# An attention block with an fp8 product on one core: one-stream prologue, rounding in the pair phases, w2 product in the output stage

**Trace summary.** One profiled execution on the slowest core, in us unless ns is written; L12 is line 12 of the kernel. 1 busy time (PEld: TensorE's weight loads), 2 busy tenths in 40 slices (PEclk: granted clock), 3 DMA queues, 4 the chain that ended last, 5 costly groups with the idle time before them and its releaser, 6 DMA issues.

```text
span 2745.5 us, 43799 instructions
## 1 busy us (share of the span) xinstructions
PE 2343.4 (85%) x17973; PEld 1281.9 (47%) x17985; DVE 1399.6 (51%) x2613; ACT 1007.0 (37%) x1641; POOL 572.4 (21%) x396
## 2 busy tenths in 40 slices
PE   2253886999999989899999989899999999999879
PEld 1242342555555434455555434455555445555544
DVE  6743343566664135566664145566664123666641
ACT  1141121455553012455553012555553003555540
POOL 5571243111111226111111226110111200111002
PEclk8556998999999999999999999999999999999989
DMA  7468431212233552112233552112234440211112
GB/s 279 144 220 313 150 111 43 82 51 67 78 115 112 190 207 90 55 51 66 82 112 126 178 207 89 55 51 66 82 112 146 162 152 12 66 51 52 55 66 96
DMA packets 143689, 305.12 MB, mean 111 GB/s; under 512 B 18028, under 2 KB 67204, under 8 KB 143492
## 3 DMA queue, kind: packets, MB, share of 16 engines
q1 hardware_dynamic: 143492, 302.33, 33.8%
HBM read 174.08 MB, written 77.59 MB: 92 GB/s over the span
## 4 chain that ended last, share of the span: by engine, by line
PE 63%; DVE 14%; POOL 7%; DMA 7%; SPq 3%; issue 3%; ACT 2%; POOLq 0%; ACTq 0%; DVEq 0%
PE long L647 36%; PE work L696 5%; PE scores L727 4%; PE scores L725 4%; PE long L659 3%; DVE p_region L1073 3%; DVE max_parts L1050 3%; PE pv L751 2%; PE pv L753 2%; PE pv L749 2%; POOL p_region L1125 2%; POOL ot_region L1124 2%; POOL p_region L1129 2%; DMA x_split<-wo_region 2%; DVE qk_rows L1042 2%
## 5 line engine op out<-in xcount | busy, mean ns | idle before, releaser
L647 PE MATMUL long<-xs_region,wqk_region 128*128 128x512 f16 x3072 | 759.2, 385 | 0.0
L1050 DVE TENSOR_REDUCE max_parts<-work 128x1 f32<-128x512 f32 (+3 forms) x768 | 408.5, 554 | 489.0 <-PE work L696 301.2
L878 ACT ACTIVATE p_region<-scores,scalars 128x512 f16<-128x512 f32 x576 | 395.4, 686 | 519.5 <-PE scores L730 335.5
L647 PEld LDWEIGHTS long<-xs_region,wqk_region 128*128 128x128 f16 x3072 | 294.3, 99 | 332.8 <-issue 23.1
L1161 POOL TENSOR_TENSOR qk_stage<-qk_rows,qk_stage 128x512 f16<-128x512 f32 x128 | 147.9, 1155 | 1392.5 <-ACT qk_stage L857 1392.5
L1073 DVE TENSOR_TENSOR p_region<-scores,p_region 128x512 f16<-128x512 f32 x576 | 392.1, 681 | 36.6 <-ACT scores L879 36.6
L879 ACT ACTIVATE scores<-scores,scalars 128x512 f32<-128x512 f32 x576 | 376.5, 654 | 0.0
L696 PE MATMUL work<-stack_region 128*128 128x128 f16 (+1 forms) x528 | 163.2, 337 | 82.9 <-DVE ot_region L1089 47.8
L749 PE MATMUL pv<-v_region,p_region 128*128 128x65 f16 x2304 | 229.2, 194 | 3.1 <-DVE o_rows L1082 3.1
L751 PE MATMUL pv<-v_region,p_region 128*128 128x64 f16 x2304 | 229.4, 196 | 0.0
L753 PE MATMUL pv<-v_region,p_region 128*128 128x65 f16 x2304 | 228.8, 193 | 0.0
(11 more groups left out here) (140 smaller groups left out, 2980.9 us busy)
## 6 DMA issues: line engine op xcount, KB each, us to landing
wqk_region<-w_split SPq DMA_DIRECT2D x64, 512.0 KB, 4.4
stack_region<-qk_stage SPq DMA_DIRECT2D x176, 128.0 KB, 2.4
w_split<-wo_region SPq DMA_DIRECT2D x32, 512.0 KB, 2.9
wo_region<-w_split SPq DMA_DIRECT2D x8, 2048.0 KB, 9.9
xs_region<-x_split SPq DMA_DIRECT2D x8, 2048.0 KB, 8.5
v_region<-ffn_part SPq DMA_DIRECT2D x64, 256.0 KB, 3.3
out_dram<-v_region SPq DMA_DIRECT2D x64, 256.0 KB, 2.1
ot_region<-in_L_attn_x_dram SPq DMA_DIRECT2D x24, 512.0 KB, 4.9
```

The lines of the kernel that those rows point to most:

```text
L647: ins = pe.matmul(bank[:, :], stationary(a, k), moving(b, k), start=(k == 0 and i == 0), stop=(k == n - 1 and i == 2))
L878: act.activation(P[:, u, 0, :], ST[n % 3][:, :], ACT.Exp, scale=s_("e_s"))
L1050: ins = v.tensor_reduce(m_part[:, h, qt, k // CH:k // CH + 1], WK[n % 2][:, off:off + w], AX.X, ALU.max)
```

**Timings so far.**

| | before |
|---|---|
| time, median of 3 | 2751.04 us (2747.73 to 2751.98) |
| profiled execution: its own time, its span | 2747.74 us, 2745.5 us |
| mean granted TensorE clock | 0.927 |
| PE busy | 2343.4 us (85%) |
| DVE busy | 1399.6 us (51%) |
| ACT busy | 1007.0 us (37%) |
| POOL busy | 572.4 us (21%) |
| HBM read, written | 174.08 MB, 77.59 MB |

**Computes.**

```python
# x: (4, 1024, 1024) fp32; W_qkv (3072, 1024), W_out (1024, 1024), input2 (1024, 1024); 16 heads of 64
xn = layernorm(x)
q, k, v = split(xn @ W_qkv.T + b_qkv)                     # to heads
attn = softmax(causal(q @ k.T * 64 ** -0.5)) @ v
ffn = ((fp8(xn * scale) / scale) @ (fp8(input2 * scale1) / scale1))   # e4m3 rounding
out = x + attn @ W_out.T + b_out + ffn
```

**Modification.** The prologue's separate loops go, and its steps become entries of PROG (`first_values`). The value weights come first: their largest magnitude is taken and they are split in place, and the value products start while the other 24 weight tiles are still to be split. For these a row's squared norm (a ScalarE pass with a sum) takes the place of the largest magnitude. The first batch's x and value weights and the first two pairs' weights stay on chip rather than going through DRAM. The next batch's first x tiles are loaded and prepared in the same stretch.

The fp8 rounding of x moves from the prologue and the value stages into the pair phases (`beside`): GpSimd sums the transposed hi and lo parts of one tile per pair phase, ScalarE scales, VectorE makes the rounding constant (two passes), GpSimd rounds (four passes), and the tile is stored, already transposed; the TensorE transposes of the rounded x go. In the first batch's phases the eight w2 tiles are rounded the same way.

The w2 product no longer has a stage. In the first three batches each of its units follows the output unit three places before (LAG) and is added into the same row in SBUF; in the last batch its 16 units go into the last two pair phases. The DRAM buffer for its result goes. The value stages of later batches keep normalising and splitting x, at other places. `ot` uses the long banks but for the last half of a batch.

```diff
+def beside(b, p):
+    if b == 0:
+        put(0, ("w2l", 0))
+        put(2, ("wy", 0))
+        put(3, ("wm", 0))
+    for gap in range(3 * NT):
+        t, part = divmod(gap, 3)
+        s = 2 * NU * (gap // 4) + 4 * (gap % 4 + 1)
+        if part == 0:
+            put(s, ("qs", b, t), *[("wr", t)] * (b == 0))
+            put(s + 2, ("qy", b, t))
+            put(s + 3, ("qm", b, t))
+        elif part == 1:
+            put(s, ("qr", b, t), *[("wd", t)] * (b == 0))
...
+        else:
+            put(s, ("qd", b, t))
+            put(s + 2, ("qw", b, t))
...
 def phase(g):
+    if b == B - 1 and p >= 6:
+        for n in range(OUT_UNITS):
+            s = 10 + 26 * n // OUT_UNITS
+            if s // (2 * NU) == p - 6:
+                fillers.setdefault(s % (2 * NU), []).append(("ffn", b, n))
...
+def first_values():
+    out = [("rv", i) for i in range(NT)] + [("xs", 0), ("g1",), ("xf", 0), ("sq", 0), ("sq", 1), ("xs", 1), ("g1s",),
+                                           ("xf", 1), ("sq", 2), ("sv", 0), ("sv", 1), ("xs", 2), ("sv", 2), ("sv", 3),
+                                           ("wvs", 0), ("xf", 2), ("sq", 3)]
...
+    for i in range(2 * NT + 1):
+        c, t = divmod(i, NT)
...
+        if i < 2 * NT:
+            out.append(("v", 0, t, c))
+        if i < 5:
+            out += [("xs", i + 3), ("xf", i + 3)]
+        out += [("sq", j) for j in range(*sq.get(i, (0, 0)))]
...
+        if i == 5:
+            out += [("g2",), ("sv", 4), ("sv", 5)]
+        if i == 6:
+            out += [("sv", 6), ("sv", 7), ("wvs", 1), ("g2s",), ("kb", 0), ("kb", 1)]
+        if i >= 9:
+            g, n = divmod(i - 9, 4)
+            out += [("proj", g, n, s) for s in range(SEGS)] + proj_tail(g, n)
+        for j in range(*split.get(i, (0, 0))):
+            out += [("w", j), ("wst", j)]
...
+        if 13 <= i < 16:
+            out += [("max", 0, j // NU, j % NU) for j in range(6 * (i - 13), 6 * (i - 13) + 6)]
...
 def outputs(b):
-    out += [("dl", b), ("outp", b, 0, 0), ("pv", g, 1, 1), ("dl2", b)] + [("mt", g + 1, 1), ("ml", g + 1, 1)] * more
-    out += [("outp", b, 0, 1), ("pvo", g, 1, 1), ("ot", g, 1), ("otl", g, 1)]
...
+    for n in range(OUT_UNITS):
+        out.append(("out", b, n))
+        if n == 0:
+            out.append(("pv", g, 1, 1))
...
+        elif n >= LAG:
+            out += [("ffn", b, n - LAG), ("ost", b, n - LAG)]
...
 def whole():
-    out = ffn(0) + values(0)
+    out = first_values()
     for b in range(B):
         for p in range(PAIRS):
             out += phase(PAIRS * b + p)
         out += outputs(b)
         if b + 1 < B:
-            out += ffn(b + 1) + values(b + 1)
+            out += values(b + 1)
...
+                elif kind == "sq":
+                    act.activation(ost[:, :, :].rearrange("p t n -> p (t n)"), four[where][j % 4], ACT.Square,
+                                   accum_out=s_("squares", NS)[:, j:j + 1]).then_inc(sq_done, 1)
...
+                elif kind == "qs":
+                    hi, lo = (xs[:, t, l, :, :].rearrange("p k f -> p (k f)") for l in range(2))
+                    g.tensor_tensor(qy, hi, lo, ALU.add).then_inc(q_sum, 1)
+                elif kind == "qr":
+                    me.step(g.tensor_tensor(qy, qy, qm, ALU.add))
+                    me.step(g.tensor_tensor(qy, qy, qm, ALU.subtract))
+                elif kind == "qd":
+                    me.step(g.tensor_scalar(qm, qy, 2.0 ** 119 * 1.125, 0.0, ALU.mult, ALU.mult))
+                    g.tensor_tensor(q_out[t % 2], qy, qm, ALU.add).then_inc(q_done, 1)
```

More of the change, by code:

```diff
@@ L38 @@
 SEGS = 4
-W_ORDER = [NT * m + i for m in (2, 1, 0, 3) for i in range(NT)]
-W2_EVERY = 3
+SPLIT = [(m, p) for p in range(PAIRS) for m in (1, 0)] + [(3, i) for i in range(NT)]
+NS = len(SPLIT)
+W_AT = {1: 0, 0: 1, 3: 2}
 SHIFT = 32768.0
@@ L58, in proj_tail, with put @@
     return [("pe", g, n), ("ph", g, n), ("stk", g, n)]
+def beside(b, p):
+    out = {}
+    def put(s, *items):
+        out.setdefault(s, []).extend(items)
+    if b == 0:
[11 more added lines that the diff above has]
+            put(s, ("qr", b, t), *[("wd", t)] * (b == 0))
+            if b == 0:
+                put(s + 3, ("ww", t), *[("w2l", t + 1)] * (t + 1 < NT))
+        else:
+            put(s, ("qd", b, t))
+            put(s + 2, ("qw", b, t))
+            if b == 0 and t + 1 < NT:
+                put(s + 2, ("wy", t + 1))
+                put(s + 3, ("wm", t + 1))
+    return {s - 2 * NU * p: out[s] for s in out if 2 * NU * p <= s < 2 * NU * (p + 1)}
 def phase(g):
     b, p = divmod(g, PAIRS)
+    more = beside(b, p)
+    fillers = {}
+    if b == B - 1 and p >= 6:
[3 more added lines that the diff above has]
+                fillers.setdefault(s % (2 * NU), []).append(("ffn", b, n))
     out = []
@@ L70, in phase @@
             out.append(("wl", g + 3))
-        if s == 0 and p == 6:
+        if s == 3 and p == 6:
             out.append(("wo0", b))
@@ L74, in phase @@
             out.append(("xsl", b + 1, s // 16))
+        if s == 0 and p == 6 and b == B - 1:
+            out += [("w2q", b), ("bl", b)] + [("yl", b, n) for n in range(OUT_UNITS)]
+        if s == 4 and p == 6 and b == B - 1:
+            out += [("xql", b, 0), ("xql", b, 1)] + [("yb", b, n) for n in range(OUT_UNITS)]
         if s == NU:
@@ L94, in phase @@
                 out.append(("proj", g + 2, s // 4, s % 4))
+        if s == 16 and p == 7 and b + 1 < B:
+            out.append(("w2q", b))
+        out += more.get(s, []) + fillers.get(s, [])
         if s == 1 and p > 0:
@@ L118, in values @@
 def values(b):
     out = []
+    at = {1 + 7 * j // 4: (b + 1) * NT + j for j in range(NT)} if b + 1 < B else {}
     for i in range(2 * NT):
@@ L125, in values @@
         out.append(("v", b, t, c))
[L126 to L156, removed]
-    return out
[L160 to L170, removed]
+        if i == 0 and at:
+            out += [("xl", (b + 1) * NT), ("xl", (b + 1) * NT + 1)]
+        if i - 1 in at:
+            k = at[i - 1]
+            out += [("xf", k), ("xsw", k)]
+            if k % NT + 2 < NT:
+                out.append(("xl", k + 2))
+        if i in at:
+            out.append(("xs", at[i]))
+    return out
 def outputs(b):
@@ L176, in outputs @@
     out = [("lo", g, 1, NU - 1)] + [("mneg", g + 1, 1)] * more
-    out += [("dl", b), ("outp", b, 0, 0), ("pv", g, 1, 1), ("dl2", b)] + [("mt", g + 1, 1), ("ml", g + 1, 1)] * more
-    out += [("outp", b, 0, 1), ("pvo", g, 1, 1), ("ot", g, 1), ("otl", g, 1)]
[L179 to L183, removed]
-    return out
+    if more:
+        out += [("bl", b)] + [("yl", b, n) for n in range(4)] + [("yb", b, n) for n in range(4)]
+    for n in range(OUT_UNITS):
+        out.append(("out", b, n))
+        if n == 0:
+            out.append(("pv", g, 1, 1))
+            if more:
+                out += [("mt", g + 1, 1), ("ml", g + 1, 1), ("xql", b, 0), ("yl", b, 4), ("yl", b, 5), ("xql", b, 1)]
+                out += [("yl", b, 6), ("yl", b, 7)] + [("yb", b, i) for i in range(4, 8)]
+            out += [("pvo", g, 1, 1), ("wo1", b)]
+        if n == 1:
+            out += [("ot", g, 1), ("otl", g, 1)]
+        if not more:
+            out.append(("ost", b, n))
+        elif n >= LAG:
+            out += [("ffn", b, n - LAG), ("ost", b, n - LAG)]
+            if n - LAG + 8 < OUT_UNITS:
+                out += [("yl", b, n - LAG + 8), ("yb", b, n - LAG + 8)]
+        if more and n % NT == NT - 1:
+            out.append(("wv", b + 1, n // NT))
+    if more:
+        for n in range(OUT_UNITS - LAG, OUT_UNITS):
+            out += [("ffn", b, n), ("ost", b, n)]
+        out += [("wl", g + 3), ("wl", g + 4)]
+    return out
+OUT_UNITS = 2 * NT
+LAG = 3
 def whole():
-    out = ffn(0) + values(0)
+    out = first_values()
     for b in range(B):
@@ L202, in numbered, with short_bank, long_banks @@
     return {key: n for n, key in enumerate(dict.fromkeys(keys))}
[L206 to L219, removed]
+def short_bank(x):
+    return (x[0] in ("max", "mt") or x[0] == "ffn" and x[1] < B - 1
+            or x[0] == "ot" and x[1] % PAIRS == PAIRS - 1 and x[2] == 1)
+def long_banks():
+    bank, before, count, now, projecting = {}, {}, [0, 0], 1, False
+    for x in PROG:
+        key = x[:3] if x[0] == "proj" else x
+        if x[0] not in ("proj", "out", "v", "ffn", "ot") or short_bank(x) or key in bank:
+            projecting = projecting and not (x[0] == "proj" and x[3] == SEGS - 1)
+            continue
+        if x[0] == "ot":
+            bank[key] = 1 - now if projecting else now
+        else:
+            now = 1 - now
+            bank[key] = now
+            projecting = x[0] == "proj"
+        before[key] = count[bank[key]]
+        count[bank[key]] += 1
+    return bank, before
+WRK = numbered(x for x in PROG if short_bank(x))
+ACC_BANK, ACC_BEFORE = long_banks()
+ACC = numbered(x[:3] if x[0] == "proj" else x for x in PROG
```

(158 more changed lines are left out.)

888 lines of the change are left out of this document (419 added, 469 removed).

**Outcome.** Faster: a run takes 7.4% less time than it did.

The kernel now takes 2545.38 us (2542.48 to 2548.92), against 2749.39 us for the kernel before on the same chips: a ratio of 0.9258, 95% interval 0.9241 to 0.9275, 204 us less. The profiled execution took 2542.48 us, its span is 2540.7 us. The kernel before took 2745.90 us beside the first four experiments and 2746.67 us beside the last two, so a difference of 4 us between kernels that were run apart says nothing.

What follows compares the result with a forecast made beforehand. Before the first pair phase, a chain of short steps was taken as the bound, with no engine near full. Savings of 178 + 35 + 5 - 20 = 198 us gave 2553 us, expected between 2500 and 2620.

Steps and rivals of the forecast that it cites:

- 38 us until the first value product: Prologue: value products start once half the value weights is split and the first x tile normalised, put at 38 us.
- 188 us of products, transposes and row maxima: TensorE before the first score: 24 products 128 us, 48 tile transposes 50 us, row maxima about 10 us.
- 60 us of waits: Before the first score: 60 us added for ScalarE-VectorE handovers and the wait on squared norms, which need all weights loaded.
- the w2 product is only moved, at 31 us: First w2 product: not saved but moved, 128 matmuls taking 31 us, so 178 of 209 us remain.
- The 35 us for the later batches' lost gaps and transposes: Later batches: losing the gap ahead of the w2 product and the transposes of rounded x saves 35 us together.
- The 5 us for filling waits with the last w2 product: Last phases: merging the last w2 product into their waits gives 5 us.
- The 20 us for the rounding in the phases: Pair phases: 40 tiles of two VectorE and four GpSimd steps cost perhaps 20 us.
- the prediction's slow case: Pair phases: GpSimd's added work doubles VectorE's time, adding 238 us, about 2790 us; chance of a slower kernel 0.04.

Runs made afterwards that it cites:

- the first four experiments: Kernel after, changed singly: products after all splits 2554.25 us; ot transposes' old steps and banks 2620.91; x statistics ahead of value product 2508.38; w2 not rounded 2527.25.
- the last two: Kernel after with ot transposes at new steps in the work banks, 2558.06 us; kernel before without fp8 rounding, 2706.01 us.

**Why the prediction of 2553 us was near, and which steps of it missed.**

The prediction was 2553 us for a measured 2545, but two of its steps missed by about 75 us each and in opposite directions, so it is luck that it came so near. Measured, the gain of 204 us has three large parts: the first score product 133.5 us earlier, as the w2 stage ahead of it went and the value stage lost most of its idle time (read from the traces), 75 us from moving the attention rows' transposes (shown by a run), and 53.5 us in the stretches between the batches' pair phases; longer phases took some of it back.

**The first score product.** The prediction put it at 285 us: 38 us until the first value product, 188 us of products, transposes and row maxima, 60 us of waits. It came at 360.2 us, and this is the step that failed: the first value product started at 50.9 us, TensorE was busy 212 us from there (the granted clock was 0.75 over the first six products and 0.81 after them, while 188 us had been added up at the full clock), and it idled 97 us instead of 60. A run showed one source: with the statistics of five x tiles issued ahead of the value product instead of behind it, the waits of 4.86 us per step went, the clock over the first six products rose to 0.96, and the kernel took 2508 us, 37 less.

**Where the earlier first score comes from.** It is 133.5 us earlier than before, the largest part of the gain. It isn't the overlap of products and splits: with all products put behind all splits the first score came at 360.2 us as well and the kernel took 9 us more. Nor is it, but for a small part, the moved rounding: the kernel before, with its fp8 rounding left out, gained 22 us up to the first score, and its splits ended at 225 us as with it (224). Read stage by stage, before: the last transposes of the weight splits end at 224 us, then come 80 us for the w2 stage and 190 us for the value stage:

```profile
224.00:303.70 79.70, 30.18 (x110) 12.23 (x112) 18.98 (x27) 2.41 (x3) 0.60 (x1) 0.67 0.76 287
303.70:493.70 190.00, 154.10 (x769) 73.78 (x768) 74.41 (x137) 31.15 (x47) 75.99 (x46) 0.91 0.27 86
```

In the w2 stage TensorE was busy 30 us. It waited 11.2 us for the rounded x to be loaded and 28.9 us for VectorE's eviction of the first products, which came behind the last weight split, and for that split ScalarE had waited 33.8 us for the store of an earlier one to free its buffer. In the timeline of the kernel before:

```profile
235.48 4.96 PE L659 MATMUL long<-wqk_region,p_region 128*128 128x512 bf16 x15 [11.22 <-DMA p_region<-x_quantised]
...
256.72 1.26 ACT L832 ACTIVATE wo_region<-scores,scalars 128x512 f16<-128x512 f32 x2 [33.84 <-DMA w_split<-wo_region]
...
269.29 15.68 PE L659 MATMUL long<-wqk_region,p_region 128*128 128x512 bf16 x63 [28.86 <-DVE v_region L1022]
```

With the products last: splits until 219 us, though the next batch's eight tiles are prepared in them too, then 141 us for the products. So 5 + 80 + 49 us: the w2 stage with its waits left this stretch (its product, 31 us, reappears in the output stage), and the value stage lost its x tiles (TensorE busy 135 us instead of 154) and most of its idle time (6 us instead of 36). No run took the w2 stage alone away, nor did one send the first batch's x and weights through DRAM again, a trip that the change drops as well (88 MB moved up to the first score before, 56 MB after). This division is read from the traces, and how much of the 80 us belongs to the transfers that are gone stays open.

**What the sum did not have.** The prediction put the move of the attention rows' transposes at nothing, without a reason. With them alone put back, steps and PSUM banks as before, the kernel took 2620.9 us: that move is worth 75 us, over a third of the gain. The step counts for most: with only the banks put back it took 2558 us; the old steps with the new banks were not run. At the old step the transposes followed the normalising of the rows they read; TensorE waited 0.3 to 1.6 us for that and soon 2.3 us for the eviction of the transposed rows. Behind that wait the granted clock fell at five of eight places in the second batch's phases (0.50 to 0.68 over the next 4 us); there, busy time was 349 us at the old steps and 339 at the new ones, for the same instructions. The Trainium skill, in "TensorE: Matmul & The Clock Gate", section "A second HAM failure mode: psum-queue depth-cycling", says that brief idling between groups that cycle through PSUM banks makes the clock swing between its levels, and that throughput suffers though the median matmul looks the same. The trace agrees in part: with the banks of before, these phases took 375.6 us with the old steps and 360.1 with the new, and 10 of the 15.5 us are busy time, under 6 are waiting; but at the new steps 21 us of idling in the same banks, in waits of at most 1.6 us, left the clock at 1.00.

**The smaller steps.** That the w2 product is only moved, at 31 us, held: its 128 matmuls in the last phases were busy 31.9 us. The 35 us for the later batches' lost gaps and transposes came out as 53 us in the stretches between phases; with the rounding left out of the kernel before, these stretches were 16 us shorter, and no run divides the rest. The 5 us for filling waits with the last w2 product did not come: with the transposes put back, so that the phases are as before but for the rounding and this product, the last batch's were 34.9 us longer, as much as the product and more. The 20 us for the rounding in the phases was near: w2's rounding left out saved 18 us, and with the transposes put back the phases of the second batch took 375.6 us against 373.3 in the kernel before, 2 us for eight x tiles. The way in which it could have become slower, VectorE slowed by GpSimd beside it, happened on a small scale. VectorE's row maxima and subtractions, which read PSUM, took 554 and 681 ns on average in both kernels. But in the first batch's phases eleven of its sixteen passes for x's rounding constant, which read and write SBUF (the on-chip working memory), ran beside GpSimd's rounding of w2 and took 1.2 to 2.7 us instead of 0.69. That makes 26 us for the sixteen instead of 11; the prediction's slow case was 238 us more.

Together, in the two profiled executions: 133.5 us by the first score, 53.5 between the phases, 0.5 at the end and 17.3 by which the four batches' phases became shorter make the 204.8 us. The 17.3 are what is left of 82.5 us that the phases gained by the moved transposes (1533.8 us with them put back, 1451.3 without), since with them put back the phases were 65 us longer than in the kernel before (1468.6 us).

**What to carry to other kernels.**

Ask of a merge what it removes from the chain, not what it lets overlap: here a stage that took 80 us for 31 us of products, and had waited for loads and stores, left the way to the first score, while the interleaving brought 9 us. Where one engine reads what another has just been told to write, issue the reader a few steps later, or the writer one step earlier. Both paid more than the waits they took away (15.5 us in a batch's phases for under 6 us of waiting, and 37 us for five waits of 4.86 us), as the granted clock stayed up. A line of the diff that only moves a step can be a third of its effect.

**What had not been expected of the hardware.**

With the attention rows' transposes at their old steps and in their old banks, a wait of 2.3 us cost TensorE more than its length at most places: behind five of eight in a batch's phases the granted clock fell, to 0.50 to 0.68 over the next 4 us, and behind three it stayed at 1.00. The phases' work took 349 us so, and 339 us with the later steps. In the kernel before the same wait of 2.3 us was followed by 0.57 to 0.69 at six of eight places. Spread over many waits of at most 1.6 us, 21 us of idle time in the same phases left the clock at 1.00; so did the waits in the kernel after, two of which are 2.0 us long. What sets the places apart stays open.

Eight fp32 transposes took 1.97 us behind a wait in the prologue, at a granted clock of 0.50, and 1.04 us between products, at 1.00. A VectorE pass over 128x1024 values from SBUF to SBUF took 0.69 us alone and 1.2 to 2.7 us beside a GpSimd pass.
